# Attention scores laid out by query, and probabilities turned by a transposing transfer, in a fused macaron block

## The edit

Scores lie by query now: a block of 128 queries by 1,024 keys in two PSUM banks, three products, and two such pairs in turn. VectorE takes the negative maximum from the block itself and ScalarE gives it to the exponential as a bias, with the sum of the row as a second result. VectorE makes the reciprocal (scaled by 2 to the 14th); ScalarE writes the normalised high half in 16 bits and VectorE the 16-bit remainder. One transposing transfer per block on the SyncE queue (128 by 2,048 16-bit values, 512 KB) turns both halves; the context of a group waits for its four transfers, lags two groups and a half behind the scores, and is 48 matmuls of 256 columns with 16-bit operands. The early scores for the maxima, the small turn and its transfers, the turns of the context and the division are gone. Rotary rows of later queries are made on GpSimd instead of VectorE, from a copy that ScalarE makes.

```diff
-RAISE = float(6 * np.log(2.0))
+RAISE = float(2 ** 14)
...
-PROB_BUFS, SPLIT_BUFS = 4, 8
...
+PROB_BUFS, SPLIT_BUFS, TURNED_BUFS = 3, 4, 2
+Q_BUFS, LEAD_Q = 3, 3
+LAG_V = 2
...
+        S_PAIR = [pre_bank, s_pair]
...
+            nc.vector.scalar_tensor_tensor(kst_lo[:, key_cols(r)], key_turned(r), SCALE, f32(kst_hi[:, key_cols(r)]),
+                                           ALU.mult, ALU.subtract).then_inc(kv.k_lo, 1)
...
+            nc.vector.tensor_copy(v_hi[:, key_tiles(r), :], k_tok[:, :, 0:LAT]).then_inc(kv.v_hi, 1)
...
+            nc.gpsimd.tensor_tensor(v_lo[:, key_tiles(r), :], k_tok[:, :, 0:LAT], v_hi[:, key_tiles(r), :],
...
+                def turn_probabilities(n, b):
+                    i = block(n, b)
+                    sp.wait_ge(at.phi, i + 1)
+                    sp.wait_ge(at.plo, i + 1)
+                    if b == 0:
+                        reach(sp, at.pv, 2 * (n - TURNED_BUFS + 1))
+                        if n == 1:
+                            sp.wait_ge(pr.wo, N_FOLD)
+                    sp.dma_start_transpose(pT[n % TURNED_BUFS][:, b, :, :],
+                                           split[i % SPLIT_BUFS].rearrange("q s k -> q (s k)")
+                                           ).then_inc(at.turned[i % SPLIT_BUFS], 16)
...
+                def turn_queries(n):
+
+                    if n == LEAD_Q:
+                        pool.wait_ge(pr.wo_hi, N_FOLD)
+                        pool.wait_ge(pr.wo_lo, N_FOLD)
+                    pool.wait_ge(at.qlat, n + 1)
+                    pool.wait_ge(ld.qcs, 16)
+                    middle = LAT + HALF
+                    for i, (out, to, here, table) in enumerate(((turned_q, slice(LAT, P), slice(LAT, P), 0),
+                                                                (rotated, slice(LAT, middle), slice(middle, P), 1),
+                                                                (rotated, slice(middle, P), slice(LAT, middle), 1))):
+                        rows_ = here.stop - here.start
+                        if i:
+                            pool.wait_ge(at.turn, 3 * (n - LEAD_Q) + i)
+                        nc.gpsimd.tensor_tensor(out[to, :, :], q_sb[here, :, :],
+                                                qcs[here, n // PAIRS, table, :].unsqueeze(1).to_broadcast([rows_, 2, HC]),
+                                                ALU.mult).then_inc(at.turn, 1)
+                    pool.wait_ge(at.turn, 3 * (n - LEAD_Q + 1))
+                    nc.gpsimd.tensor_tensor(q_sb[LAT:P, :, :], turned_q[LAT:P, :, :], rotated[LAT:P, :, :], ALU.add
+                                            ).then_inc(at.qtok, 1)
+                    pool.wait_ge(at.qtok, n + 1)
...
+                def exps(n, b):
+
+                    i = block(n, b)
+                    act.wait_ge(at.mx, i + 1)
+                    reach(act, at.plo, i - PROB_BUFS + 1)
+                    nc.scalar.activation(prob[i % PROB_BUFS][:, :], S_PAIR[i % 2], ACT.Exp, bias=low_max[n % 2][:, b:b + 1],
+                                         accum_out=total[n % 2][:, b:b + 1]).then_inc(at.e, 1)
+
+                def round_off(n, b):
+
+                    i = block(n, b)
+                    act.wait_ge(at.rec, i + 1)
+                    reach(act, at.turned[i % SPLIT_BUFS], 16 * (i // SPLIT_BUFS))
+                    nc.scalar.activation(split[i % SPLIT_BUFS][:, 0, :], prob[i % PROB_BUFS][:, :], ACT.Copy,
+                                         scale=rec[n % 2][:, b:b + 1]).then_inc(at.phi, 1)
+
+                def context_high(n):
+                    act.wait_ge(at.pv, 2 * (n + 1))
+                    reach(act, at.op, n)
+                    nc.scalar.activation(cT_hi[:, :], O_BANK[:, 0:HC], ACT.Copy, scale=1.0 / RAISE
+                                         ).then_inc(at.cT_hi, 1)
 
...
+                    for b in range(HG):
+                        exps(n, b)
+                        if (n, b) == (0, 0):
+                            output_weights_high(act, 3)
+                        if b:
+                            round_off(n, b - 1)
+                        elif n:
+                            round_off(n - 1, HG - 1)
+                        if b == 0 and LEAD_Q <= n + LEAD_Q - 1 < NG and n:
+                            queries_out(n + LEAD_Q - 1)
+                        if b == 1 and n + LEAD_Q < NG:
+                            latent_queries(n + LEAD_Q)
+                        if b == 1 and n > LAG_V:
...
+                def maximum(n, b):
+
+                    i = block(n, b)
+                    dve.wait_ge(at.s, i + 1)
+                    nc.vector.reduce_max(low_max[n % 2][:, b:b + 1], S_PAIR[i % 2], AX, negate=True).then_inc(at.mx, 1)
+
+                def reciprocal(n, b):
+
+                    i = block(n, b)
+                    dve.wait_ge(at.e, i + 1)
+                    nc.vector.tensor_scalar(lowered[n % 2][:, b:b + 1], total[n % 2][:, b:b + 1], 1.0 / RAISE, None, ALU.mult
+                                            ).then_inc(at.lowered, 1)
+                    dve.wait_ge(at.lowered, i + 1)
+                    nc.vector.reciprocal(rec[n % 2][:, b:b + 1], lowered[n % 2][:, b:b + 1]).then_inc(at.rec, 1)
+
+                def remainder(n, b):
+
+                    i = block(n, b)
+                    dve.wait_ge(at.phi, i + 1)
+                    nc.vector.scalar_tensor_tensor(split[i % SPLIT_BUFS][:, 1, :], prob[i % PROB_BUFS][:, :],
+                                                   rec[n % 2][:, b:b + 1], split[i % SPLIT_BUFS][:, 0, :],
+                                                   ALU.mult, ALU.subtract).then_inc(at.plo, 1)
+
+                def context_low(n):
...
+                    for b in range(HG):
+                        if b + 1 < HG:
+                            maximum(n, b + 1)
+                        elif n + 1 < NG:
+                            maximum(n + 1, 0)
+                        reciprocal(n, b)
+                        if b:
+                            remainder(n, b - 1)
+                        elif n:
+                            remainder(n - 1, HG - 1)
+                        if b == 1 and n > LAG_V:
+                            context_low(n - LAG_V - 1)
+                        if b == 0 and n == PAIRS + LAG_V + 1:
...
+                def scores(n, b):
+
+                    i = block(n, b)
+                    if i == 0:
+                        pe.wait_ge(kv.k_lo, 4)
                         pe.wait_ge(f.sg, MT * CHUNKS)
                         pe.wait_ge(f.hf, MT * CHUNKS)
-                    reach(pe, at.half, b - 1)
-                    pe.matmul(U_BANK[b % 2], block_of(q_hi[0], b), kst_hi[:, 0:CH], start=True, stop=True
-                              ).then_inc(at.pre_a, 1)
-
...
+                    for t, (q, k) in enumerate(((low, kst_hi), (high, kst_lo), (high, kst_hi))):
+                        for e in range(SEQ // 512):
+                            ins = pe.matmul(S_PAIR[i % 2][:, e * 512:(e + 1) * 512], q, k[:, e * 512:(e + 1) * 512],
+                                            start=(t == 0), stop=(t == 2))
                     ins.then_inc(at.s, 1)
...
+                def context(n, part):
+
+                    if part == 0:
+                        if n == 0:
+                            pe.wait_ge(kv.v_lo, 4)
+                        for b in range(HG):
+                            i = block(n, b)
+                            pe.wait_ge(at.turned[i % SPLIT_BUFS], 16 * (i // SPLIT_BUFS + 1))
+                        reach(pe, at.cT_lo, n)
+                    tiles = range(part * KT // 2, (part + 1) * KT // 2)
+                    for kt in tiles:
+                        for t, (v, half) in enumerate(((v_lo, 0), (v_hi, 1), (v_hi, 0))):
+                            for h in range(2):
+                                ins = pe.matmul(O_BANK[LAT * h:LAT * (h + 1), 0:HC], v[:, kt, :],
+                                                pT[n % TURNED_BUFS][:, 2 * h:2 * h + 2, half * KT + kt, :],
+                                                start=(kt == 0 and t == 0), stop=(kt == KT - 1 and t == 2),
+                                                skip_group_check=True)
...
-                first_maxima(0)
-                first_maxima(1)
                 key_down(pe, 2)
...
+                    scores(n, 0)
+                    if n == 0:
+                        fold_output(pe, 3)
+                    if n > LAG_V:
+                        context(n - LAG_V - 1, 1)
+                    scores(n, 1)
+                    if n + LEAD_Q < NG:
+                        project(n + LEAD_Q)
+                    scores(n, 2)
+                    if n >= LAG_V:
+                        context(n - LAG_V, 0)
+                    scores(n, 3)
+                    if n > LAG_V:
+                        output(n - LAG_V - 1)
+                    if n == SECOND_NORM + 1:
+                        pe.wait_ge(at.qlat, NG)
+                        norm_transpose(pe, LAST)
```

(166 more changed lines are left out.)

345 lines of the change are left out of this document (44 added, 301 removed).

## The program it belongs to

```python
    query = jnp.concatenate([q_nope, q_pe], axis=-1)            # 16 heads, 128 + 64
    key = jnp.concatenate([k_nope, k_pe_h], axis=-1)
    scores = jnp.einsum('bqhd,bkhd->bhqk', query, key) * scale
    probs = jax.nn.softmax(scores, axis=-1)
    ctx = jnp.einsum('bhqk,bkhd->bqhd', probs, v).reshape(b, s, NH * DV)
    return jnp.einsum('bsc,oc->bso', ctx, out_w)
...
    x = x + 0.5 * _L0_ffn_ref(_layernorm(x, axis=-1), ...)
    x = x + _L0_attn_ref(_layernorm(x, axis=-1), ...)
    x = x + 0.5 * _L0_ffn_ref(_layernorm(x, axis=-1), ...)
```

## Baseline

| | before |
|---|---|
| median of 3 runs | 329.96 us (329.75 to 331.24) |
| the profiled execution | 329.89 us |
| its span, slowest core | 328.1 us |
| PE busy | 317.1 us (97%) |
| DVE busy | 247.6 us (75%) |
| ACT busy | 229.5 us (70%) |
| POOL busy | 227.9 us (69%) |

### One profiled run, no edit

How to read it: one execution, slowest core, us unless ns; L and a number is a source line. 1 busy time by engine, 2 the same in 40 slices (tenths; PEclk the granted TensorE clock), 3 DMA queues, 4 the chain that set the end, 5 groups by cost and what they waited for, 6 DMA issues and landing times. The chain is left out here.

```text
span 328.1 us, 5724 instructions; the slowest of 8 cores (327.3 to 328.1 us)
## 1 busy us (share of the span) xinstructions
PE 317.1 (97%) x1896; PEld 258.4 (79%) x1896; DVE 247.6 (75%) x422; ACT 229.5 (70%) x422; POOL 227.9 (69%) x207
## 2 busy tenths in 40 slices
PE   6999999989898999999999999999999999999996
PEld 6876989877566787787887877878778777778896
DVE  3497988788887787877877878779778778875632
ACT  2648533514568888897988888979888898767432
POOL 3454864774369997988888879888888798443423
PEclk9999999999999999999999999999999999999999
DMA  5999400000000000000000000000000000000010
GB/s 141 310 339 312 143 0 2 17 1 2 2 2 1 0 2 2 0 3 16 0 3 2 3 1 0 3 1 2 1 1 2 1 1 2 1 4 0 0 34 32
DMA packets 4748, 11.37 MB, mean 35 GB/s; under 512 B 624, under 2 KB 3568, under 8 KB 4080
## 3 DMA queue, kind: packets, MB, share of 16 engines
q1 hardware_dynamic: 4432, 10.88, 10.6%
q10 hardware_dynamic: 288, 0.14, 0.1%
HBM read 10.43 MB, written 0.52 MB: 33 GB/s over the span
## 5 line engine op out<-in xcount | busy, mean ns | idle before, releaser
L1086 ACT ACTIVATE prob<-s_pair,raise_p 128x512 f32<-128x512 f32 x128 | 87.2, 685 | 23.9 <-PE s_pair L1590 20.6
L851 POOL TENSOR_TENSOR odd_lows<-prob,p_hi 128x512 f16<-128x512 f32 x53 | 74.0, 1415 | 19.4 <-ACT p_hi L1098 15.8
L1334 DVE TENSOR_REDUCE mx<-pre_bank 128x1 f32<-128x1024 f32 x58 | 70.9, 1223 | 19.9 <-PE pre_bank L1540 19.3
L851 POOL TENSOR_TENSOR even_lows<-prob,p_hi 128x512 f16<-128x512 f32 x53 | 73.5, 1402 | 17.4 <-ACT p_hi L1098 12.9
L1098 ACT ACTIVATE p_hi<-prob 128x512 fp32r<-128x512 f32 x120 | 75.1, 625 | 0.0
L1590 PE MATMUL s_pair<-q_hi,kst_lo 128*128 128x512 f32 x128 | 52.1, 407 | 0.0
L1590 PE MATMUL s_pair<-q_hi,kst_hi 128*128 128x512 f32 x128 | 50.2, 392 | 0.0
L1590 PE MATMUL s_pair<-q_lo,kst_hi 128*128 128x512 f32 x128 | 50.0, 391 | 0.0
L1607 PE MATMUL pair<-p_hi,vst 128*128 128x512 f32 x128 | 40.0, 394 | 0.0
L1540 PE MATMUL pre_bank<-kst_hi,q_hi 128*128 128x512 f32 x116 | 36.3, 394 | 1.2 <-DVE mx L1334 0.8
L1590 PEld LDWEIGHTS s_pair<-q_hi,kst_hi 128*128 128x128 f32 x128 | 24.0, 188 | 5.4
(11 more groups left out here) (243 smaller groups left out, 766.2 us busy)
## 6 DMA issues: line engine op xcount, KB each, us to landing
qn_raw<-in_qn SPq DMA_DIRECT2D x2, 1024.0 KB, 15.6
ow_raw<-in_ow SPq DMA_DIRECT2D x1, 2048.0 KB, 20.4
kvu<-in_kvu SPq DMA_DIRECT2D x1, 1024.0 KB, 11.2
qp_raw<-in_qp SPq DMA_DIRECT2D x1, 1024.0 KB, 20.0
dn_raw<-in_dn SPq DMA_DIRECT2D x1, 768.0 KB, 15.0
x<-in_x SPq DMA_DIRECT2D x2, 256.0 KB, 4.3
gu_raw<-in_gu SPq DMA_DIRECT2D x2, 256.0 KB, 6.5
gu_raw<-in_gu SPq DMA_DIRECT2D x1, 512.0 KB, 8.5
```

The costliest lines, as they stand in the source:

```text
L851: vec.tensor_tensor(p_lo[n % 2][:, kt, :], prob[:, kt % PROB_BUFS, :], f32(p_hi[:, kt % SPLIT_BUFS, :]), ALU.subtract).then_inc(done, 1)
L1086: nc.scalar.activation(prob[:, kt % PROB_BUFS, :], S_BANK[kt % 2], ACT.Exp, bias=raise_p[:, :], scale=SCALE).then_inc(at.e, 1)
L1334: nc.vector.reduce_max(mx[n % 2][:, b:b + 1], maxima_bank(n, b), AX).then_inc(at.mx, 1)
```

## Expected

The prediction took the attention loop to set the time, with VectorE replacing TensorE as its limit. Start, loop and end summed as 330 - 4 - 4 + 4 = 326 us, likely between 314 and 354 us.

## On the chip

New time over old: 1.191, so slower.

The changed kernel took 395.89 us (median of 4 runs, 391.94 to 399.01) against 330.1 us before: ratio 1.191, 95% interval 1.182 to 1.200. It is 19% slower: 66 us between the medians, 63 us by the ratio. Two of the four runs were slow ones, and ratios and intervals compare fast runs alone, so they are not quite the quotients of the medians.

A forecast was written before the change was run, and what follows sets the result against it.

The forecast's parts named there:

- the start: Before the attention loop: the maxima chain falls away and the scores start about 4 us sooner.
- the end: From last exponential to context, 6.7 us before: a remainder, a transfer and a whole context add 4 us.
- the loop term: Attention loop: 16 groups at 12.7 us, limited by VectorE, take 203 us instead of 207 us, 4 us less.
- some waiting between the in-order engines: Attention loop, per group: waiting lifts VectorE's 12.5 us to 12.7 us.
- VectorE's price: Attention loop, per block: maximum 1.22, remainder about 1.22, two small operations near 0.18 each, hand-over about 0.2; 3.0 us.
- The feared rival: Loop's 64 transposing transfers: at 3.6 us each, groups take 14.4 us, total about 354 us; chance of slower overall 0.39.
- The transfer in that sum: End of the kernel: one transposing transfer in the lengthened chain, estimated at about 3.5 us.
- the price of the narrow context matmuls: TensorE in the loop: 48 narrow context matmuls replace 16 wide ones and need 3 to 5 us a group.
- TensorE's busy time in a group: Attention loop: TensorE's work per group after the change, 10.7 to 12.7 us against 12.9 us before.

## Looking back

### Why the prediction was wrong

The forecast was 326 us, a little faster; it came out at 396 us, beyond the range. It summed three terms: the start 4 us earlier, the loop 4 us shorter because VectorE would be its limit at 12.7 us a group, and the end 4 us longer.

**The main cause** is the order of work in the loop. The context of a group waited until the one before had been read out of a single PSUM bank, and that readout stood in ScalarE's and VectorE's queues behind a high half and a remainder of a later group, which themselves waited for a transfer or for scores. The fourth scores of each group stood behind this context on TensorE. In the trace these waits are 50.6 us, 13 of them, and the loop grew from 207.4 to 259.3 us. With a second bank for the context, and all else alike, the kernel took 351.5 us instead of 395.9 us. With the single bank but the readout one block earlier it took 349.2 us. Measured against the kernel before beside each of them, the cost fell from 19.1% to 5.4% and 5.6%: either edit gives back about 45 of 63 us.

**The step that failed was the loop term.** It added the busy times of one engine and set 0.2 us a group for "some waiting between the in-order engines". That is the length of each engine's list, not of the way round through four queues. The wait was in the diff: the context waits on the low context of the group before, and the line that makes it comes after the high half of block 0 and its transfer. A round traced through the diff, with the times that the changed kernel shows, would have been 4.6 us (transfer), 1.2, 1.3 and 0.4 us (high half, remainder, low context), then two half contexts, two blocks of scores and the output product, 14 us even at full clock against the 12.9 us of a group before. Even with the 3.5 us that the forecast took for a transfer it would have been 13.0 us, not 12.7 us. The rounds in the trace took 15 to 17 us.

**The clock was not in the sum.** The idle gaps of 3 to 5 us on TensorE were followed by stretches at the lower granted clock (0.84 over the loop, against 1.0 before). A half context took 2.77 us instead of 1.45 us and the next scores 2.86 instead of 1.58 us. With idle turns in the gaps, which kept the clock at 0.96 or more, the kernel took 375.7 us. So some 20 us of the cost came through the clock. It followed the waits: with a second bank, and no idle turns, the clock was back at 0.95 to 0.97. That these 20 us lie within the 45 us follows from this; no run measured it.

**VectorE's price left out its neighbour.** The forecast was 3.0 us a block with a remainder of 1.22 us. Undisturbed, a remainder takes 1.27 us and a block 2.6 us, less than forecast. But the change moved the rotation of the queries to GpSimd, and a remainder beside it took up to 2.4 us, its neighbour on GpSimd up to 2.3 instead of 1.3 us. This was hidden behind the larger wait in the changed kernel (mean 1.40 us) and came forth with two banks (1.65 us). With two banks and GpSimd's query work cut to almost nothing, the kernel took 335.0 us, 16.6 us less than with two banks alone, and its loop 190 us. That loop is 17 us shorter than before the change, though part of the work is left out of it: TensorE's relief is real, but hardly to be had beside this collision. The Trainium skill, page "SBUF — State Buffer", section "Who interferes with whom", says that a VectorE instruction with two SBUF inputs contends with a GpSimd instruction that reads SBUF, and calls the port pair that they share an exclusive lock. The traces agree: 1.27 us becomes 2.37 us beside a GpSimd operation of 1.26 us, so nearly the whole length of the one is added to the other. Timelines of the changed kernel, VectorE, then GpSimd:

```profile
96.52 2.37 DVE L1274 SCALAR_TENSOR_TENSOR split<-prob,rec,split 128x1024 f16<-128x1024 f32 x1
96.54 1.26 POOL L929 TENSOR_TENSOR xn<-q_sb,qcs 64x512 f32<-64x512 f32 x1 [2.23 <-ACT q_sb L996]
```

**The feared rival was not the cause.** A transfer was thought to need under 3.1 us; four together were issued in 9.66 us, 2.4 us each, which is 217 GB/s (four times 512 KB over 9.66 us). With transfers of half the size, the high half alone, the kernel still took 390.0 us. With two banks and half the size it took 343.2 us, so of the 351.5 us with two banks 4 us (by the ratios) to 8 us hang on transfer time. The Trainium skill, page "DMA: Bandwidth & Descriptors", section "Latency and other measured facts", has 261 GB/s for a transposing transfer with a non-contiguous middle dimension and 350 to 400 GB/s for a contiguous one; the measured rate here is lower than both.

**The end was under-sized.** From the last exponential to the last readout of a context it took 20.5 us (345.6 to 366.1) against 6.7 us before, where 4 us more were forecast. The transfer in that sum, 3.5 us, was an estimate that no run shows: with both halves a transfer landed 4.3 us after issue at the least, 5.0 us in the median. But the transfers did not hold the end. The four last cannot be issued before an older context frees their buffer, and take 10.1 us in a row; the last was issued at 353.3 us and had landed by 359 us, while TensorE came to the last context only at 363.25 us, out of other work. With transfers of half the size this stretch was again 20.4 to 20.5 us on every core. What stands ahead of the last context is TensorE's own list: one and a half older contexts, the output products of two groups, and all first and three of the second products of the feed-forward layer, with short waits for ScalarE and VectorE between them. Timelines of the changed kernel, SyncE's queue, then ScalarE, then TensorE:

```profile
345.34 10.06 SPq L832 DMA_TRANSPOSE pT_odd<-split  x4
```

```profile
344.44 1.12 ACT L1028 ACTIVATE prob<-s_pair,low_max 128x1024 f32<-128x1024 f32 x1 [5.94 <-DVE low_max L1259]
...
366.10 0.38 ACT L1042 ACTIVATE cT_hi<-pair 128x256 fp32r<-128x256 f32 x1 [2.55 <-PE pair L1414]
```

```profile
363.25 0.30 PE L1414 MATMUL pair<-pT_odd,v_lo 128*64 128x256 f16 x2
```

That it is the order on TensorE is read from the trace; no run changed that order. With two banks the end was no shorter (49.9 us), which is why that kernel stays 5% behind although its loop (213.4 us on the slowest core) is only 6 us longer than before. There the last context was read out 22.9 to 26.4 us after the last exponential, and 20.5 us with transfers of half the size as well, so in that kernel some 5 us of the end hang on transfers.

**Right** was the start (4.4 us earlier, where 4 us were forecast) and near enough the price of the narrow context matmuls: 24 of them in 1.45 us at full clock, 2.9 us a group, just under the 3 to 5 us given. TensorE's busy time in a group at full clock, 11.7 us, lies in the 10.7 to 12.7 us of the forecast. These were prices of single engines; what was missing was the way between them.

### What to carry to other kernels

When every engine's list of work gets shorter but several lists are coupled, sum the way round: start at a buffer that is reused, follow the wait to the instruction that frees it, and count what stands ahead of that instruction in its own queue. A readout that frees a single bank belongs at the earliest place in its queue, ahead of anything that waits for a slow transfer. And before elementwise work is moved to GpSimd, look at what VectorE does at that time with two operands from SBUF: the work is not free there, but can cost both engines most of its length.

### What the hardware showed that was not expected

- A transposing transfer from SBUF to SBUF of 128 by 2,048 16-bit values: issue 2.2 us in the median, 2.4 us each when four follow one another, landing after 5.0 us. With 128 by 1,024 values: 1.26 us and 3.2 us.
- VectorE's remainder of 128 by 1,024 (two SBUF inputs and a 16-bit output) took 1.27 us alone and up to 2.4 us beside GpSimd; running transfers did not stretch it.
- An exponential with a row sum on ScalarE is two instructions: 1.12 us and 0.19 us for reading the sum.
